# A two-layer mixture-of-experts kernel: a fixed first block for every expert, expert rows scattered to tokens, state products on VectorE, and the first batch's tail by halves

## The edit

The first block of each expert in a group becomes its own: blocks 0 to 7 belong to experts 0 to 7, their weights stay in a buffer for a whole layer (loaded two experts at a time), and only the blocks over these load weights into the ring. The row of a token carries two more values, its place in the token order and its gate. The gate scales the second product's rows when they are copied out, and GpSimd scatters each finished block by the places straight to the tokens' rows, which are then loaded as a whole and summed with the identity. The second bias enters each block of layer 0 as one more product. The products of k and v go from GpSimd to VectorE, and the states of both batches run by halves of 512 tokens. The group norm and layer norm of batch 0 in layer 1 are done by halves, and the fixed order of every engine is another one.

```diff
+NV = [q - NE for q in NQ]
+NVMAX = max(NV)
 UNIT = 4
-UNITS = [(q + UNIT - 1) // UNIT for q in NQ]
-U0 = [sum(UNITS[:g]) for g in range(NG + 1)]
-WR, XG, HID, YR, VS = 5, 3, 2, 6, 4
+
+
+def units_of(g):
+
+    own, over = list(range(NE)), list(range(NE, NQ[g]))
+    if GT[g] == NT:
+        return [[own[u]] + over[2 * u:2 * u + 2] for u in range(NE)]
+    return [own[2 * u:2 * u + 2] + over[2 * u:2 * u + 2] for u in range(NE // 2)]
+
+
+UNITS = [units_of(g) for g in range(NG)]
+UNIT_LIST = [(g, qs) for g in range(NG) for qs in UNITS[g]]
+U0 = [sum(len(u) for u in UNITS[:g]) for g in range(NG + 1)]
+BLOCKS = [(g, q, m, o) for m, (g, qs) in enumerate(UNIT_LIST) for o, q in enumerate(qs)]
+UNIT_END = [sum(len(qs) for _, qs in UNIT_LIST[:m + 1]) for m in range(len(UNIT_LIST))]
+OVER = [n for n, (g, q, m, o) in enumerate(BLOCKS) if q >= NE]
+NTH_OVER = {n: r for r, n in enumerate(OVER)}
+OWN_END = [max(n for n, (g, q, m, o) in enumerate(BLOCKS) if q == e and GROUPS[g][0] == 0) for e in range(NE)]
+assert all(sorted(q for u in UNITS[g] for q in u) == list(range(NQ[g])) for g in range(NG))
+WR, XG, HID, YR, VS = 4, 4, 2, 6, 4
...
+REC = 2 * FH
+C_IDX, C_GATE = P, P + 1
+RW = P + 4
+NOWHERE = 1 << 20
+SET_OPS = 16
...
+            def own_weights():
+                for F in range(2):
+                    for e in range(0, NE, 2):
+                        yield
+                        if F:
+                            sp.wait_ge(s_p2, max(OWN_END[e], OWN_END[e + 1]) + 1)
+                        sp.dma_start(w_own[:, e:e + 2, :], wp_d[F * NE + e:F * NE + e + 2].rearrange("e p n -> p e n")).then_inc(s_own[e // 2], 16)
+
             def weights():
+                for r, n in enumerate(OVER):
+                    g, q, _, _ = BLOCKS[n]
+                    yield
+                    if r == 0:
+                        sp.wait_ge(s_zeroed, 16 * NG)
+                    sp.wait_ge(s_expert, g + 1)
+                    if r >= WR:
+                        sp.wait_ge(s_p2, OVER[r - WR] + 1)
+                    e = sp.value_load(expert[0:1, g, q - NE:q - NE + 1], min_val=0, max_val=2 * NE - 1)
+                    sp.dma_start(w_ring[:, r % WR, :], wp_d[bass.ds(e, 1)].rearrange("o p n -> p (o n)")).then_inc(s_w[r % WR], 16)
+
+            def slots():
+                for m, (g, qs) in enumerate(UNIT_LIST):
+                    yield
+                    sp.wait_ge(s_put, 16 * TOPK * G0[g + 1])
+                    if m >= XG:
+                        sp.wait_ge(s_xt, UNIT_END[m - XG])
+                        for n in range(UNIT_END[m - XG] - len(UNIT_LIST[m - XG][1]), UNIT_END[m - XG]):
+                            sp.wait_ge(s_yst[n % YR], 16 * (n // YR + 1))
+                    for o, q, count in runs_of(qs):
+                        sp.dma_start(xg[:, m % XG, o:o + count, :],
+                                     xg_rows[g][q * P:(q + count) * P, :].rearrange("(q p) n -> p q n", p=P)).then_inc(s_xg[m % XG], 16)
+
+            def sums_in():
                 for g in range(NG):
-                    for q in range(NQ[g]):
-                        n = Q0[g] + q
+                    F, b, blocks_ = GROUPS[g]
+                    mine_ = y_rows[g].rearrange("(p k t) n -> p k (t n)", p=P, k=TOPK)
+                    for k, i in enumerate(blocks_):
                         yield
-                        if q == 0:
-                            sp.wait_ge(s_expert, g + 1)
-                        if n >= WR:
-                            sp.wait_ge(s_p2, n - WR + 1)
-                        e = sp.value_load(expert[0:1, g, q:q + 1], min_val=0, max_val=2 * NE - 1)
-                        sp.dma_start(w_ring[:, n % WR, :], wp_d[bass.ds(e, 1)].rearrange("o p n -> p (o n)")).then_inc(s_w[n % WR], 16)
-
-            def slots():
-                for g in range(NG):
-                    for u in range(UNITS[g]):
-                        m = U0[g] + u
-                        qs = in_unit(g, u)
-                        yield
-                        if u == 0:
-                            sp.wait_ge(s_put, 16 * TOPK * G0[g + 1])
-                        if m >= XG:
-                            gone = m - XG
-                            og = max(k for k in range(NG) if U0[k] <= gone)
-                            sp.wait_ge(s_xt, Q0[og] + in_unit(og, gone - U0[og])[-1] + 1)
-                        sp.dma_start(xg[:, m % XG, 0:len(qs), :],
-                                     xg_rows[g][qs[0] * P:(qs[-1] + 1) * P, :].rearrange("(q p) n -> p q n", p=P)).then_inc(s_xg[m % XG], 16)
-
-            def rows():
-                for g in range(NG):
-                    for q in range(NQ[g]):
-                        n = Q0[g] + q
-                        yield
-                        sp.wait_ge(s_ys, n + 1)
-                        sp.dma_start(y_rows[g][q * P:(q + 1) * P, :], ys[:, n % YR, :]).then_inc(s_yst[n % YR], 16)
+                        if k == 0:
+                            for p in range(YR):
+                                sp.wait_ge(s_yst[p], 16 * ((Q0[g + 1] - 1 - p) // YR + 1))
+                        sp.dma_start(pair_of_rows[b][:, :, i * BLK:(i + 1) * BLK],
+                                     mine_[:, :, k * BLK:(k + 1) * BLK]).then_inc(s_got[k], 16)
...
-            def gets():
-
-                for g in range(NG):
-                    for t in range(GT[g]):
-                        for k in range(TOPK):
-                            yield
-                            if t == 0 and k == 0:
-                                for p in range(YR):
-                                    pool.wait_ge(s_yst[p], 16 * ((Q0[g + 1] - 1 - p) // YR + 1))
-                                if g:
-                                    pool.wait_ge(s_fin, B0[g])
-                            pool.indirect_dma_start(yt[:, k, t, :], None, y_rows[g],
-                                                    bass.IndirectOffsetOnAxis(row_of[:, g, k, t:t + 1], 0)).then_inc(s_got[t // TPB], 16)
-
-            def products():
-
-                for b in range(NB):
-                    A = A1[b]
-                    for part in spans(b):
-                        at0, width = part[0] * BLK, len(part) * BLK
-                        for j in range(HK):
-                            m = loads_before(b, step(b, part[0], j))
-                            yield
-                            pool.wait_ge(*read_count(b, job("k"), part[-1]))
-                            pool.wait_ge(s_vs[m % VS], 16 * (m // VS + 1))
-                            pool.tensor_tensor(vs[m % VS][:, 0:width], A["K"][:, at0:at0 + width], vs[m % VS][:, 0:width],
-                                               ALU.mult).then_inc(s_kv[b], 1)
-
-            merged(ORDER.get("POOL", ""), p=puts(), g=gets(), k=products())
+            def rows_back():
+
+                for n, (g, q, m, o) in enumerate(BLOCKS):
+                    yield
+                    pool.wait_ge(s_ys, n + 1)
+                    pool.indirect_dma_start(y_rows[g], bass.IndirectOffsetOnAxis(xg[:].bitcast(I32)[:, m % XG, o, C_IDX:C_IDX + 1], 0),
+                                            ys[:, n % YR, :], None, bounds_check=P * TOPK * NT - 1,
+                                            oob_is_err=False).then_inc(s_yst[n % YR], 16)
+
+            merged(ORDER.get("POOL", ""), p=puts(), y=rows_back())
...
-                    act.activation(ys[:, n % YR, :], second_bank(n), ACT.Copy).then_inc(s_ys, 1)
+                    act.activation(ys[:, n % YR, :], second_bank(n), ACT.Copy,
+                                   scale=xg[:, m % XG, o, C_GATE:C_GATE + 1]).then_inc(s_ys, 1)
...
+                        of = ident[:, q:q + 1] if q < NE else of_over[:, g, q - NE:q - NE + 1]
+                        pe.matmul(second_bank(n), of.broadcast_to([P, P]), b2[:], start=True, stop=False)
...
-                    pe.wait_ge(s_dg, g + 1)
-                    pe.wait_ge(s_got[k], 16 * TOPK * TPB * sum(GT[og] > TPB * k for og in range(g + 1)))
-                    if F == 0:
-                        pe.wait_ge(s_gT, BPB * (g + 1))
+                    pe.wait_ge(s_got[k], 16 * sum(GT[og] > TPB * k for og in range(g + 1)))
                     for n in range(TPB):
-                        t = TPB * k + n
-                        if F == 0:
-                            pe.matmul(rest[:, n * P:(n + 1) * P], b2[:], gT[g][:, t * P:(t + 1) * P], start=True, stop=False)
+                        at0 = i * BLK + n * P
                         for r in range(TOPK):
-                            last = pe.matmul(rest[:, n * P:(n + 1) * P], yt[:, r, t, :], dg[:, r, t, :],
-                                             start=(F == 1 and r == 0), stop=(r == TOPK - 1))
+                            last = pe.matmul(rest[:, n * P:(n + 1) * P], pair_of_rows[b][:, r, at0:at0 + P], ident[:],
+                                             start=(r == 0), stop=(r == TOPK - 1))
...
+            def attn1_sums(b, i):
                 for j in range(HK):
```

(149 more changed lines are left out.)

412 lines of the change are left out of this document (184 added, 228 removed), and 27 rows, old and new, of the table ORDER.

## The computation

```python
def layer(x, attn, ffn, c, wmod):
    mod = (silu(c) @ wmod).reshape(B, 6, 1, -1)
    sa, ca, ga, sb, cb, gb = (mod[:, j] for j in range(6))   # ga, gb: size held at 0.25 or more
    x = x + ga * attn(layernorm(x) * (1 + ca) + sa)
    return x + gb * ffn(layernorm(x) * (1 + cb) + sb)

def attn0(x):                      # a running maximum and exponent-weighted sums over time
    r, v, k = split(x @ W_rvk.T)
    return (sigmoid(r) * wkv_scan(-exp(time_decay), time_first, k, v)) @ W_out.T

def attn1(x):                      # 16 heads of 8; token-dependent mixes, decay d
    r, k, v, g, d = ...            # low-rank mixes, then 128x128 projections
    def step(S, (r, k, v, d)):
        kv = k[..., :, None] * v[..., None, :]
        y = einsum('bhk,bhkj->bhj', r, S + u * kv)
        return d[..., None] * S + kv, y
    return (groupnorm(scan(step, 0, ...)) * ln_g + ln_b) * silu(g @ ...) @ Wo.T

def ffn(x):                        # 8 experts, hidden width 512, 2 experts per token
    w, idx = top_k(softmax(x @ Wr + br), 2);  w = w / w.sum()
    h = act(x @ W1[e] + b1[e])     # GELU in layer 0; SiLU and no biases in layer 1
    return sum over the token's two experts e of  w_e * (h @ W2[e] + b2[e])

x: (2, 1024, 128) float32;  out = layer 1 after layer 0
```

## Baseline

| | before |
|---|---|
| time, median of 3 | 574.48 us (570.32 to 583.12) |
| profiled execution, its own time | 574.09 us |
| its span | 572.3 us |
| busy: TensorE, VectorE, ScalarE, GpSimd | 454.0, 274.1, 209.9, 178.2 us |
| mean granted TensorE clock | 0.876 of full speed |
| chain that ended last: TensorE, VectorE, issue, DMA, GpSimd | 56%, 27%, 6%, 5%, 3% |
| HBM read, written | 74.36, 19.27 MB |

### Profiler output for the unedited kernel

One profiled execution on the slowest core, in us unless ns is written; L12 is line 12 of the kernel. 1 busy time (PEld: TensorE's weight loads), 2 busy tenths in 40 slices (PEclk: granted clock), 3 DMA queues, 4 the chain that ended last, 5 costly groups with the idle time before them and its releaser, 6 DMA issues.

```text
span 572.3 us, 8035 instructions
## 1 busy us (share of the span) xinstructions
PE 454.0 (79%) x2601; PEld 343.7 (60%) x2601; DVE 274.1 (48%) x545; ACT 209.9 (37%) x491; POOL 178.2 (31%) x166
## 2 busy tenths in 40 slices
PE   6963754699967999899577878957989998979852
PEld 4631442599967984457325573315678788969842
DVE  0589787320400055349965278589856634101010
ACT  3277310177743534645210203412323343424420
POOL 2000008400656300321773003832420413652322
PEclk9987655889996999979987969769989999999985
DMA  7900005249996733837211003725776588797811
GB/s 286 389 17 0 0 0 220 84 147 318 290 329 197 246 115 101 229 103 214 80 42 33 0 1 111 248 64 165 230 220 197 186 256 265 242 329 255 280 52 41
DMA packets 54072, 94.15 MB, mean 165 GB/s; under 512 B 7336, under 2 KB 33552, under 8 KB 53648
## 3 DMA queue, kind: packets, MB, share of 16 engines
q1 hardware_dynamic: 49936, 85.26, 46.8%
q0 software_dynamic: 4096, 8.40, 4.5%
HBM read 74.36 MB, written 19.27 MB: 164 GB/s over the span
## 4 chain that ended last, share of the span: by engine, by line
PE 56%; DVE 27%; issue 6%; DMA 5%; POOL 3%; ACT 2%; SPq 1%; POOLq 0%; DVEq 0%; ACTq 0%
PE PP L899 11%; PE PP L886 11%; PE PP L966 8%; DVE arena L1350 7%; DVE arena L1359 4%; PE PP L927 3%; PE PP L770 3%; PE PP L762 3%; PE PP L754 2%; PE PP L819 2%; POOL xg_rows L491 2%; DVE arena L1317 2%; DMA xg<-xg_rows 2%; PE PP L866 2%; DVE arena L1134 1%
## 5 line engine op out<-in xcount | busy, mean ns | idle before, releaser
L491 POOL DMA_INDIRECT xg_rows<-htok,row_of x64 | 70.0, 1094 | 194.6 <-DVE row_of L1250 176.6
L899 PE MATMUL PP<-w_ring,hid 128*128 128x128 f32 x792 | 106.1, 284 | 4.8 <-ACT hid L644 4.6
L899 PEld LDWEIGHTS PP<-w_ring,hid 128*128 128x128 f32 x792 | 97.8, 195 | 17.9 <-issue 15.9
L886 PE MATMUL PP<-xs,w_ring 128*128 128x128 f32 x792 | 103.3, 281 | 1.8 <-issue 1.6
L886 PEld LDWEIGHTS PP<-xs,w_ring 128*128 128x128 f32 x792 | 97.3, 197 | 9.6 <-issue 8.9
L506 POOL DMA_INDIRECT yt<-y_rows,row_of x64 | 65.7, 1027 | 75.2 <-DMA y_rows<-ys 56.4
L520 POOL TENSOR_TENSOR arena<-arena 128x512 f32<-128x512 f32 (+1 forms) x24 | 38.7, 1622 | 114.7 <-DMA arena<-v_rows 111.4
L1287 DVE SCALAR_TENSOR_TENSOR x<-PP,gate,x 128x512 f32<-128x512 f32 x8 | 6.0, 750 | 119.4 <-PE PP L927 119.4
L640 ACT ACTIVATE hid<-PP,b1q 128x128 f32<-128x128 f32 x184 | 50.8, 377 | 19.2 <-PE PP L886 19.0
L652 ACT ACTIVATE ys<-PP 128x128 f32<-128x128 f32 x99 | 28.2, 285 | 68.6 <-PE PP L899 68.5
L644 ACT ACTIVATE hid<-PP 128x512 f32<-128x512 f32 x53 | 31.7, 597 | 46.8 <-PE PP L886 43.8
(11 more groups left out here) (173 smaller groups left out, 585.6 us busy)
## 6 DMA issues: line engine op xcount, KB each, us to landing
w_ring<-experts_dram SPq DMA_DIRECT2D x99, 512.0 KB, 4.8
y_rows<-ys SPq DMA_DIRECT2D x99, 64.0 KB, 4.6
xg<-xg_rows SPq DMA_DIRECT2D x21, 256.0 KB, 3.3
xg_rows<-arena SPq DMA_DIRECT2D x3, 1472.0 KB, 9.2
arena<-v_rows SPq DMA_DIRECT2D x8, 512.0 KB, 6.0
arena<-v_rows SPq DMA_DIRECT2D x16, 256.0 KB, 4.8
xg_rows<-arena SPq DMA_DIRECT2D x2, 960.0 KB, 14.2
x<-x_t_dram SPq DMA_DIRECT2D x4, 256.0 KB, 4.9
```

The lines of the kernel that those rows point to most:

```text
L491: pool.indirect_dma_start(xg_rows[g], bass.IndirectOffsetOnAxis(row_of[:, g, k, t:t + 1], 0), htok[:, t, :], None, bounds_check=NQ[g] * P - 1,
L886: last = pe.matmul(PP[:, n % 2, c * P:(c + 1) * P], w_ring[:, n % WR, c * P:(c + 1) * P], xs[:, m % 2, o:o + P], start=True, stop=True)
L899: last = pe.matmul(second_bank(n), hid[:, n % HID, c * P:(c + 1) * P], w_ring[:, n % WR, FH + c * P:FH + (c + 1) * P], start=(c == 0), sto ...
```

## On the chip

The edit saved 10.3% of the run time.

| | before | after |
|---|---|---|
| time, median (lowest to highest) | 573.76 us (569.34 to 583.12, 10 runs) | 517.97 us (510.15 to 528.78, 10 runs) |
| ratio, 95% interval | | 0.897 [0.892, 0.902] |
| profiled execution, its span | 574.09 us, 572.3 us | 510.64 us, 508.9 us |

The change makes the kernel faster by about 56 us by the medians. The ratios leave out slow executions (more than 1.5% above the fastest of their kernel; six of ten after the change), the medians don't, so that the gain by the ratio is larger, 59 of 572.5 us.

What follows compares the result with a forecast made beforehand. TensorE was taken to set most of the time, VectorE the state stretches, so gains came only from gaps. Terms of -3 -9 +7 -15 -5 +2 gave -23 us, about 550 us, range 528 to 578.

Steps and rivals of the forecast that it cites:

- the gathers' price: Scatter replacing gathers: 3 us gained at the end, 9 of roughly 15 us in the middle, before batch 0's second attention.
- the expert stretches: Expert blocks: TensorE busy nearly throughout, DMA engines busy 85 to 88% of the time, so gains only from gaps.
- The sum: Whole kernel: gains and costs added to -23 us, including 5 us off DMA waits between expert blocks.
- The state on VectorE: Batch 0's state: sixteen steps of scan and two products, about 42 us instead of about 35, 7 us dearer.
- The tail by halves: Batch 0's tail, 48 us, overlaps with batch 1's projections by halves: a gain of 15 us.
- The resident weights: Expert loads fall from 99 to 75, relieving DMA waits between blocks: a gain of 5 us.
- the bias products: Bias products of 46 blocks, against those removed from the sums, add 2 us.
- The way to the other side: Puts queue behind GpSimd's 99 scatters and VectorE's states set both batches' path: 590 us; chance of slower 0.19.

## Looking back

### Why the kernel gained 56 us where 24 were predicted

**The main cause is the scatter straight to tokens, with the order that it allows.** With the results again stored by block and gathered by token, and all other parts of the change kept, the kernel took 582.5 us in the order of the change and 569.8 us in an order in which TensorE was given other work while the later gathers ran. That is 1.020 and 1.000 of the kernel before, where the changed kernel has 0.897 (518.0 us by the median): the whole gain, 59 us by the ratio, was gone both times. In the order of the change TensorE waited 70.8 us for gathered rows, against 15.9 us for scattered ones. In the moved order it waited only 36.1 us, but the stretch of batch 0's tail and batch 1's projections, which had lost its mixing of the two batches, took 92.2 us instead of 67.6.

The kernel before had covered its gathers too: it waited for them once, 14.0 us at the end. It paid with its order, with twelve of batch 1's expert blocks ahead of batch 0's second attention where four stand now; that attention now starts 18.7 us sooner after the first expert block, and most of the eight blocks run beside batch 0's state on VectorE. So the gain is not a smaller sum of waits for rows (14.0 us before, 15.9 after), but an order in which nothing has to be put in front of the sums. An order with gathers like that of before, but with the other three parts of the change, was not run; what the scatter is worth against it is open, and 59 to 70 us is its price in the two orders that were. The undone parts do not add up, 59 for the scatter, 28 to 32 for the halves, 16 for the products and 13 for the weights being far over 59: the scatter and the halves shorten the same stretch, and each part was undone in an order laid out for all of them.

**The step that failed: the gathers' price.** The prediction had it at 12 us, 3 at the end and 9 in front of batch 0's second attention, "as TensorE has other work there". It took that other work as given, though it stood in front of batch 0's sums and can stand elsewhere, and it gave the other groups' gathers no term. What the traces show in its place:

- In front of batch 0's second attention the stretch from the first block on became 18.7 us shorter, and with gathers put back it was 16 us longer again, not 9. From the last block's scatter or store to the sums, 8.0 us pass now, and 26.4 us did with gathers put back: a store of 3.9, sixteen issues 1.25 us apart and a landing of 2.6.
- The batch-1 and layer-1 groups, which go through the same store, gathers and sums, stood at nothing. This was the largest omission. With gathers put back in the order of the change, TensorE waited 13.2 us for them in the stretch of batch 0's tail, which grew by 18.3 us, and 21.4 us in layer 1's blocks, which grew by 24.9. In the moved order it waited for none in either, and they grew by 24.6 and 6.2 us for other reasons.
- At the end it was 6.6 us, not 3. The scatter landed in 2.1 us and the load in 3.6, where 5 and 4 had been assumed from the scatters and loads before. At the end there is little other traffic (74 GB/s in the last stretch, 172 in the one before it).

The prediction also read the expert stretches as nearly full, with the DMA engines busy 85 to 88% of the time. That holds for single slices of 40 us; over the two expert stretches the DMA share was 0.74 and 0.75, and TensorE was idle for 16.2 us of layer 1's blocks, for ScalarE's copies (4.6 us) and many smaller waits. Only 0.4 us of them are left. The sum had 5 us for that stretch, which became 26.3 us shorter.

**The clock was lower where TensorE waited longer.** In the tail stretch with gathers in the moved order TensorE was idle 21.0 us instead of 6.7, and its instructions took 71.3 us at a mean granted clock of 0.72 instead of 60.9 at 0.85. Within it, the first 19 us, idle for 5.9, ran at 0.50 to 0.53, about the lower level of 1.2 GHz, and 350 to 370 us, idle for 1.7, at the full 2.4 GHz (1.00). So the stretch grew by 24.6 us with 14.3 us more of idle time. The prediction counted waits alone.

**The state on VectorE was under-priced, and yet rightly moved.** Predicted for batch 0 were 42 us instead of 35; from its first to its last instruction it took 48.6 instead of 35.3. The scan of 1.23 to 1.29 us and the two products of 0.69 are about what was assumed; the carry copies (0.15 us each) and the gaps bring a step to 2.87 us instead of 2.6, 46 us for sixteen, and between the halves another 2.7 us go to a sum and two waits. But the products are not a mere price: with the 32 products back on GpSimd the kernel took 528.3 us, 10 more by the medians and 16 by the ratios (0.924 against 0.897). VectorE was then as busy without them (273.1 us) as with them (272.6), because its own scans and products grew beside GpSimd's (a state product from 693 to 961 ns). Of that run, 12.5 us are also one wait of TensorE for batch 1's state (3.6 us in the changed kernel), whose products stood behind GpSimd's other work in its fixed order, so the price is not that of the slowing alone.

**The tail by halves came out as predicted in its own stretch, 15 us.** With batch 0's tail done whole again, the tail stretch grew from 67.6 to 83.6 us (16.0), but the median by 22.9 us and the time by the ratios by 32 (0.953 against 0.897). The difference is not explained; the profile's own start took 10 us longer, and no halving is there. With batch 1's projections moved behind batch 0's routing on top of it the kernel took about the same (541.4 against 540.9 us, ratios 0.945 and 0.953 with overlapping intervals): the gain comes from starting the first half's work while the second half is still on its way. With the tail whole, where the other batch's work is slotted shows no difference; with the halves kept it does, as the moved order above lost 24.6 us in that stretch.

**The resident weights were near their size, 5 us, but not for the reason given.** The prediction had them relieve waits for DMA between blocks. In the kernel before TensorE waited 0.2 us in all for weights, and in two places, 9.0 us, for loads of token rows, so that the size came near is in part luck. Loaded again for each group, at 82.9 MB instead of 70.3 on the hardware queue, the kernel took 525.1 us, 7 more by the medians and 13 by the ratios. The intervals of the two ratios, [0.903, 0.935] and [0.892, 0.902], only just part, so the size is rough. In that run TensorE was idle for 3.5 us of layer 1's blocks, 2.6 of them for rows to be summed and none for weights, and the stretch was 4.8 us longer. The 2 us for the bias products weren't measured by themselves.

**The way to the other side did not occur.** GpSimd was to be the new bottleneck, with puts behind 99 scatters. It is busy 171.4 us, 34% of the span, no more than before (178.2 us), as the gathers and products it lost weigh as much as the scatters it gained. What differs is when they run: a scatter goes out while later blocks compute, and gathers could only start when the group's last block was stored.

**What stays open:** layer 1's blocks are 26.3 us shorter than before. They give back 6.2 us with the gathers back and the order moved, 24.9 with the gathers back and the order kept, and 4.8 with the weights loaded again; how the rest splits between the order and the other parts was not isolated.

### What to carry to other kernels

A pass that can start only when the last piece of a group is through is paid at every group whose successor needs it, either as a wait or as other work that stands in front of that successor, however idle its engine is on average: price it once for every group, and ask at each what the bottleneck engine does meanwhile and where that work could stand otherwise. Turning gathers behind the group into a scatter behind each piece moves the issues off the chain without making them fewer or cheaper (99 scatters stand here for 64 gathers). When a part is undone to price it, let the fixed order follow before the price is believed, and don't add up the prices of parts that shorten the same stretch.

### What the runs showed of the hardware

VectorE's instructions on SBUF tiles grew beside GpSimd's elementwise products: a scan of 128x512 with a carry from 1,293 to 1,790 ns, a product from 693 to 961 ns, so that handing 32 products to the other engine freed none of VectorE's time. The Trainium skill says in "SBUF — State Buffer", section "Who interferes with whom", that VectorE and GpSimd share a pair of ports under an exclusive lock; the rows of that run agree with it, and no run here shows the lock itself.

A scatter of one block (128 rows of 512 bytes) landed 2.13 us after the start of its issue at the end, with hardly any other traffic, and 2.09 us behind batch 0's last block of layer 0, and cost GpSimd 1.02 us on average; gathers followed each other 1.25 us apart. So it is the issues, and not the landing, that make a row of them long. The Trainium skill's "DMA: Bandwidth & Descriptors", section "Anatomy of one DMA — SWDGE (gpsimd) path", gives a fit by which 64 KB take an estimated 2.15 us; the trace agrees.

The same start code reached its first expert block anywhere from 107.2 to 117.2 us. Why is not shown: twelve early products took 1.40 us in some of these profiles and 2.56 us in others, but the first block came at 110.9 us in one of the former and at 109.1 us in one of the latter. One profile of each kernel therefore says nothing on differences below some 10 us in that stretch.
